# A four-layer graph network: transfers of x and of weights beside the projections, and late scatters dealt over three of them

### What does this kernel compute?

```python
edge_index = jnp.stack([src, dst]); edge_index_t = jnp.stack([src, dst], axis=1)
h = relu(layernorm(x)); x = x + L0(h)   # relu(segment_sum(w * (h @ W0.T)[dst], src) + b)
h = relu(layernorm(x)); x = x + L1(h)   # 8-head attention: q, k, v = h @ W.T + b; softmax over edges; agg @ Wo.T + bo
h = relu(layernorm(x)); x = x + L2(h)   # GAT: xl = h @ W, logits by att_src, att_dst, softmax, sum, layernorm * gamma + beta
h = relu(layernorm(x)); x = x + L3(h)
# L3: messages = relu(concat(h[i], h[j], edge_attr) @ mW1 + mb1) @ mW2 + mb2
#     aggregated = segment_sum(messages, i)
#     h + relu(concat(h, aggregated) @ uW1 + ub1) @ uW2 + ub2
```

### What does the change do?

`LATE` splits the 104 late scatters into 28 in p0, 54 in p1 and 22 in p2. The store of x ahead of the attention is issued by ScalarE at the start of p1 (`beside`), not in a phase of its own. The load of x behind it is cut into 26 single tiles (`arriving`), issued by SyncE in p2 with two in flight; VectorE waits for a tile's arrival in front of `finish`. The weights and rows of the third layer are loaded beside p2 into the room of weights that are no longer used, and the second edge phase gets other rooms of the same total size. Of the eight loads ahead of p5 two stay there; six are issued by ScalarE at the start of p5. The diff also has two places, left out here, where `k.beta` and `k.gamma` are used without `[:, :]`, since they are now views.

```diff
@@ -39,7 +39,7 @@
 EF = E // P
 EB = EF + 1
 REST = E - EF * P
-LATE = (36, 68)
+LATE = (28, 54, 22)
 EN = EB - sum(LATE)
 BUCKETS, DIGITS = 16, 3
 BIG = 1e30
...
@@ -1002,7 +1002,7 @@
 
 @phase
 def project_phase(nc, new_semaphore, k, name, blocks, width, weights, prepare, finish, prepare_on="act", keep=None, store=None,
-                  setup=None, room=None, beside=(), late=None):
+                  setup=None, room=None, beside=(), late=None, arriving=None):
 
 
 
...
@@ -1032,6 +1032,7 @@
         s_step = sem("step")
         s_beside = sem("beside")
         s_late = [sem(f"late{n}") for n in range(8)] if late else None
+        s_arrived = [sem(f"arrived{u}") for u in range(2)]
         s_kept = [sem(f"kept{u}") for u in range(2)]
         s_stored = [sem(f"stored{u}") for u in range(2)]
         stores = len(store(0, slots[:, 0, :])) if store else 0
...
@@ -1088,6 +1089,8 @@
                         dve.wait_ge(s_out, t + 1)
                         if stores and not first:
                             dve.wait_ge(s_stored[u], 16 * stores * i)
+                        if arriving:
+                            dve.wait_ge(s_arrived[u], 16 * (i + 1))
                         finish(chain, t, ps_out[:, u, 0:width], slots[:, u, :], spare[:, u, :, :]).then_inc(s_done, 1)
                 if prepare_on == "dve":
                     for u in range(2):
...
@@ -1124,6 +1127,13 @@
 
             @block.sync
             def _(sp):
+                if arriving:
+                    for t in range(T):
+                        if t >= 2:
+                            sp.wait_ge(s_arrived[t % 2], 16 * (t // 2))
+                        sp.dma_start(*arriving(t)).then_inc(s_arrived[t % 2], 16)
+                    for u in range(2):
+                        sp.wait_ge(s_arrived[u], 16 * (T // 2))
                 if keep:
                     def keeps(i, first):
                         for u in range(2):
...
@@ -2372,14 +2382,15 @@
                     return nc.vector.tensor_tensor(slot[:, 0:2 * D], ps[:, 0:2 * D], k.bvkq[:, 0:2 * D], ALU.add)
                 project_phase(nc, k, "p1", KC, 3 * D, k.wvkq, normed, query_key_value,
                               store=lambda t, slot: [(rows_of(value_key_table, t), slot[:, 0:2 * D])],
-                              late=(EN + LATE[0], EB))
-                load_phase(nc, "s_x1_out", [(x_table.rearrange("(t p) d -> p t d", p=P), k.x[:, :, :])])
+                              late=(EN + LATE[0], EN + LATE[0] + LATE[1]),
+                              beside=[(x_table.rearrange("(t p) d -> p t d", p=P), k.x[:, :, :])])
 
 
                 rooms = [k.x[:, :, :].rearrange("p t d -> p (t d)"), k.wvkq[:, :, :].rearrange("p b d -> p (b d)"),
                          k.w0[:, :, :].rearrange("p b d -> p (b d)"), k.bvkq[:, :], k.b0[:, :]]
                 attend_phase(nc, k, "l1", value_key_table, query, sums1, C ** -0.5, keep_largest=False, rooms=rooms)
-            load_phase(nc, "s_x1_in", [(k.x[:, :, :], x_table.rearrange("(t p) d -> p t d", p=P))])
+            k.w2, k.b2, k.att_dst = k.w0, k.b0, k.wvkq[:, 0, 0:D]
+            k.gamma, k.beta, k.att_src = (k.bvkq[:, n * D:(n + 1) * D] for n in range(3))
             with ExitStack() as layer:
                 inverse = sb("inverse1", [P, T, H], F32, layer)
 
...
@@ -2399,26 +2410,25 @@
                 def add_to_x(step, t, ps, slot, spare):
                     step(nc.vector.tensor_tensor(spare[:, 0, 0:D], ps, k.bo[:, :], ALU.add))
                     return nc.vector.tensor_tensor(tile_ap(k.x, t), tile_ap(k.x, t), spare[:, 0, 0:D], ALU.add)
-                project_phase(nc, k, "p2", KC, D, k.wo, divide, add_to_x, prepare_on="dve", setup=inverses)
+                project_phase(nc, k, "p2", KC, D, k.wo, divide, add_to_x, prepare_on="dve", setup=inverses,
+                              late=(EN + LATE[0] + LATE[1], EB),
+                              arriving=lambda t: (k.x[:, t, :], x_table[t * P:(t + 1) * P, :]),
+                              beside=[(k.w2[:, :, :], a['L2_gnn_W'].rearrange("(o p) i -> p o i", p=P))] + [
+                                  (row, a['L2_gnn_' + n].partition_broadcast(P))
+                                  for row, n in ((k.b2[:, :], 'bias'), (k.gamma, 'gamma'), (k.beta, 'beta'))] + [
+                                  (row, a['L2_gnn_' + n].rearrange("h c -> (h c)").partition_broadcast(P))
+                                  for row, n in ((k.att_src, 'att_src'), (k.att_dst, 'att_dst'))])
             attention.close()
 
 
             norm_stats(nc, k, "n2", k.x)
             with ExitStack() as layer:
                 k.xl = sb("xl", [P, T, D], F32, layer)
-                k.w2 = sb("w2", [P, KC, D], F32, layer)
-                k.b2, k.gamma, k.beta, k.att_src, k.att_dst = (
-                    sb(n, [P, D], F32, layer) for n in ("b2", "gamma", "beta", "att_src", "att_dst"))
-                load_phase(nc, "s_w_layer2", [(k.w2[:, :, :], a['L2_gnn_W'].rearrange("(o p) i -> p o i", p=P))] + [
-                    (row[:, :], a['L2_gnn_' + n].partition_broadcast(P))
-                    for row, n in ((k.b2, 'bias'), (k.gamma, 'gamma'), (k.beta, 'beta'))] + [
-                    (row[:, :], a['L2_gnn_' + n].rearrange("h c -> (h c)").partition_broadcast(P))
-                    for row, n in ((k.att_src, 'att_src'), (k.att_dst, 'att_dst'))])
                 k.of_src, k.of_dst = sb("of_src", [P, T, H], F32, layer), sb("of_dst", [P, T, H], F32, layer)
 
                 def rows_and_logits(step, t, ps, slot, spare):
-                    step.then(nc.vector.tensor_tensor(spare[:, 0, 0:D], ps, k.att_src[:, :], ALU.mult))
-                    step.then(nc.vector.tensor_tensor(spare[:, 1, 0:D], ps, k.att_dst[:, :], ALU.mult))
+                    step.then(nc.vector.tensor_tensor(spare[:, 0, 0:D], ps, k.att_src, ALU.mult))
+                    step.then(nc.vector.tensor_tensor(spare[:, 1, 0:D], ps, k.att_dst, ALU.mult))
                     nc.vector.tensor_copy(slot[:, 0:D], ps)
                     step.wait(1)
                     step.then(nc.vector.tensor_reduce(slot[:, D:D + H], spare[:, 0, 0:D].rearrange("p (h c) -> p h c", h=H),
...
@@ -2433,8 +2443,10 @@
                               store=lambda t, slot: [(rows_of(xl_table, t), slot[:, 0:D + H])])
                 k.of_dst_parts = sb("of_dst_parts", [P, T, 3, H], BF16, layer)
                 sums2 = sb("sums2", [P, T, D + 2 * H], F32, layer)
+                spare_room = sb("spare_room", [P, 7 * D], F32, layer)
                 logit_parts_phase(nc, k)
-                attend_phase(nc, k, "l2", xl_table, k.of_dst_parts, sums2, 1.0, keep_largest=True, rooms=rooms[1:])
+                attend_phase(nc, k, "l2", xl_table, k.of_dst_parts, sums2, 1.0, keep_largest=True,
+                             rooms=[spare_room[:, :], rooms[1][:, D:]])
                 combine_loops_phase(nc, k, sums2)
                 norm_stats(nc, k, "n3", k.xl)
                 norm_of_layer_phase(nc, k)
...
@@ -2472,14 +2484,16 @@
             w_m2, w_u1 = sb("w_m2", [P, HID // P, D], F32, layer), sb("w_u1", [P, HID // P, HID], F32, layer)
             w_u2 = sb("w_u2", [P, HID // P, D], F32, layer)
             b_m2, b_u1, b_u2 = (sb(n, [P, w], F32, layer) for n, w in (("b_m2", D), ("b_u1", HID), ("b_u2", D)))
-            load_phase(nc, "s_update_loads", [
-                (k.x[:, :, :], x_table.rearrange("(t p) d -> p t d", p=P)),
+            load_phase(nc, "s_message_loads", [
+                (w_m2[:, :, :], a['L3_gnn_mW2'].rearrange("(b p) n -> p b n", p=P)),
+                (b_m2[:, :], a['L3_gnn_mb2'].partition_broadcast(P))])
+            update_loads = [
+                (w_u1[:, :, :], a['L3_gnn_uW1'].rearrange("(b p) n -> p b n", p=P)),
+                (b_u1[:, :], a['L3_gnn_ub1'].partition_broadcast(P)),
                 (h3[:, :, :], h3_table.rearrange("(t p) d -> p t d", p=P)),
-                (w_m2[:, :, :], a['L3_gnn_mW2'].rearrange("(b p) n -> p b n", p=P)),
-                (w_u1[:, :, :], a['L3_gnn_uW1'].rearrange("(b p) n -> p b n", p=P)),
                 (w_u2[:, :, :], a['L3_gnn_uW2'].rearrange("(b p) n -> p b n", p=P)),
-                (b_m2[:, :], a['L3_gnn_mb2'].partition_broadcast(P)), (b_u1[:, :], a['L3_gnn_ub1'].partition_broadcast(P)),
-                (b_u2[:, :], a['L3_gnn_ub2'].partition_broadcast(P))])
+                (b_u2[:, :], a['L3_gnn_ub2'].partition_broadcast(P)),
+                (k.x[:, :, :], x_table.rearrange("(t p) d -> p t d", p=P))]
 
             def copy_sums(step, t, u, rows):
                 return nc.scalar.copy(rows, tile_ap(sums3, t))
...
@@ -2488,7 +2502,7 @@
             def messages(step, t, ps, slot, spare):
                 return nc.vector.scalar_tensor_tensor(tile_ap(received, t), b_m2[:, :], degree[:, at(t, 1)], ps,
                                                       ALU.mult, ALU.add)
-            project_phase(nc, k, "p5", HID // P, D, w_m2, copy_sums, messages)
```

(5 more changed lines are left out.)

### What does the profiler show before the change?

One profiled execution on the slowest core, in us unless ns is written; L12 is line 12 of the kernel. 1 busy time (PEld: TensorE's weight loads), 2 busy tenths in 40 slices (PEclk: granted clock), 3 DMA queues, 4 the chain that ended last, 5 costly groups with the idle time before them and its releaser, 6 DMA issues. The chain is left out here.

```text
span 4014.0 us, 62542 instructions
## 1 busy us (share of the span) xinstructions
PE 2966.1 (74%) x11557; PEld 1931.9 (48%) x11603; DVE 2994.7 (75%) x6089; ACT 2093.2 (52%) x4688; POOL 2167.7 (54%) x2219
## 2 busy tenths in 40 slices
PE   4788855555674777777654776773489999999698
PEld 3677733333443565556433444442234444444456
DVE  8999855555544999899785777778668888888445
ACT  3699833333312565566215666662237777777321
POOL 2777577777665666666106777771015555555100
PEclk9899977777787999899886778776699999999899
DMA  4003033333315666666314444442246666665400
GB/s 139 7 15 45 19 99 102 103 105 103 66 55 173 192 193 198 192 190 194 73 42 122 123 122 121 121 120 25 89 128 174 175 179 173 175 179 169 134 0 32
DMA packets 286136, 468.36 MB, mean 117 GB/s; under 512 B 103065, under 2 KB 191487, under 8 KB 285929
## 3 DMA queue, kind: packets, MB, share of 16 engines
q0 software_dynamic: 127360, 355.00, 31.5%
q1 hardware_dynamic: 153605, 101.78, 9.6%
q10 hardware_dynamic: 5102, 10.84, 0.7%
HBM read 425.87 MB, written 41.87 MB: 117 GB/s over the span
## 5 line engine op out<-in xcount | busy, mean ns | idle before, releaser
L2064 POOL DMA_INDIRECT x_nodes<-dst_table,m_idx x440 | 416.5, 947 | 587.1 <-ACT m_idx L2072 296.5
L1310 POOL DMA_INDIRECT l_gathered<-xl_table,l_idx x448 | 465.4, 1039 | 339.8 <-ACT l_idx L1322 191.7
L1310 POOL DMA_INDIRECT l_gathered<-value_key_table,l_idx x448 | 451.1, 1007 | 243.0 <-issue 130.5
L1784 PE MATMUL l_ps_sums<-l_values,l_is_lane 128*128 128x257 f32 x880 | 322.2, 529 | 252.1 <-ACT l_values L1760 251.3
L1177 POOL DMA_INDIRECT l_gathered<-h_table,l_idx x440 | 417.3, 948 | 167.6 <-issue 114.2
L2166 PE MATMUL m_ps_sums<-x_nodes 128*128 128x512 f32 x880 | 466.7, 612 | 9.7 <-ACT x_nodes L2095 4.7
L1446 PE MATMUL l_ps_sums<-l_values,l_is_lane 128*128 128x272 f32 x896 | 348.2, 527 | 103.8 <-DVE sums L1581 48.7
L2153 PE MATMUL m_ps_hidden<-src_parts,m_lane_is 128*128 x880 | 417.3, 556 | 5.0 <-issue 3.6
L554 PE MATMUL ps_place<-place_chunks,place_lanes 128*128 128x440 f32 x1664 | 366.8, 377 | 70.2 <-ACT place_chunks L523 38.1
L1581 DVE TENSOR_TENSOR sums<-sums,l_ps_sums 128x264 f32 (+1 forms) x896 | 377.6, 421 | 48.6 <-PE l_ps_sums L1446 16.4
L1446 PE MATMUL l_ps_sums<-x_nodes 128*128 128x264 f32 x896 | 294.2, 446 | 148.3 <-ACT x_nodes L1333 74.2
(11 more groups left out here) (337 smaller groups left out, 6079.4 us busy)
## 6 DMA issues: line engine op xcount, KB each, us to landing
l_lane_row<-lane_rows_a SPq DMA_DIRECT2D x224, 128.0 KB, 3.5
m_lane_row<-lane_rows SPq DMA_DIRECT2D x88, 160.0 KB, 3.9
l_gathered<-value_key_table,l_idx POOLq DMA_INDIRECT x448, 3.9
l_gathered<-xl_table,l_idx POOLq DMA_INDIRECT x448
l_gathered<-h_table,l_idx POOLq DMA_INDIRECT x440, 2.7
x_nodes<-dst_table,m_idx POOLq DMA_INDIRECT x440, 4.0
value_key_table<-p_slots SPq DMA_DIRECT2D x26, 256.0 KB, 2.0
x_nodes<-x_table SPq DMA_DIRECT2D x2, 3328.0 KB, 12.6
```

The lines of the kernel that those rows point to most:

```text
L1310: pool.indirect_dma_start(gathered[:, c, j, :], None, table, bass.IndirectOffsetOnAxis(idx[:, c, j:j + 1], 0))\
L1784: nc.tensor.matmul(ps_sums[:, G * u + j, 0:width], is_lane[:, u, j, :], values[:, u, j, :], start=True, stop=True).then_inc(s_sums, 1)
L2064: pool.indirect_dma_start(gathered[:, c, :], None, table, bass.IndirectOffsetOnAxis(idx[:, u, j:j + 1], 0))\
```

### How long did it take before?

| what | value |
|---|---|
| time, median of 3 (lowest, highest) | 4015.85 us (4011.61, 4017.92) |
| profiled execution: time, span | 4016.03 us, 4014.0 us |
| mean granted TensorE clock | 0.873 of full |
| busy: PE, DVE, ACT, POOL | 2966.1, 2994.7, 2093.2, 2167.7 us |
| `x_nodes<-x_table`, 3328 KB, 2 times: issue to landing | 12.6 us |
| `x_table<-x_nodes`, 3328 KB, from SyncE: issue to landing | 11.3 us |
| `value_key_table<-p_slots`, 256 KB, 26 times: issue to landing | 2.0 us |
| `rec_b<-late_attr,late_pos` scatters: number, median of one on GpSimd | 104, 958 ns |

### Did it help?

The kernel now needs 1.6% less time.

The changed kernel takes 3946.63 us (median of 4, 3944.14 to 3952.41), the kernel before 4013.73 us (median of 4, 4008.49 to 4017.92, on the same chips). The ratio is 0.9836, with a 95% interval of 0.9818 to 0.9853: 67.1 us less. The profiled execution took 3945.98 us.

What follows compares the result with a forecast made beforehand. Bound by what stands between projections: phases end with their slowest engine, and load or store phases idle all engines. 10 + 24 + 12 + 7.5 + 10 = 63.5 us, less some 2, from 4015.9 gives 3954 us, range 3940 to 3969.

Steps and rivals of the forecast that it cites:

- Eight scatters fewer in p0: First projection: VectorE idled 13.3 us for GpSimd's attribute scatters; at 1.26 us each, eight fewer give back 10 us.
- The wait at the end of p1: Second projection: VectorE idled 29.7 us for late scatters, then the store of x; about 5 us remain, 24 us saved.
- The load of x ahead of p2: The p2 projection began 13.2 us late behind this load; tile by tile it hides, 12 us saved.
- The strongest way to a slower kernel: In p2, 13 pairs of tile loads at 12.6 us each stretch it from about 50 to 164 us; time about 4068 us.
- The 22 scatters moved to p2: In p2 they take 28 us of a stage of about 50 and cost nothing.
- The weights' load ahead of p3: It held ScalarE for 8.9 us ahead of p3; 7.5 us saved.
- Ahead of p5: ScalarE idled 32.8 us; two small loads remain, about 5 us, plus about 13 us of held issues; 10 us come back.
- Transfers that meet: In the first tiles of p1 and p2, transfers that meet cost some 2 us, taken off the sum saved.

### Why was the prediction right?

(p0, p1, p2, p3 and p5 are projections of the 26 row tiles; l1 is the attention's edge phase behind p1.) The main cause of the measured 67.1 us is idle time taken away between the stages: phases in which only a transfer ran, and the tail of a phase in which only GpSimd still scattered. The five gaps that the change touches lost 68.3 us of idle time between the two profiles (97.8 us before, 29.6 after), with the engines' busy times nearly unchanged. Undoing the change part by part gave it back where it had been: with the scatters dealt 36 and 68 again the kernel took 22.9 us more, with the store of x in a phase of its own 15.1 us more, with the load of x ahead of p2 13.1 us more, and with the weights ahead of p3 and p5 25.5 us more. The four sum to 76.6 us, 9.5 above the whole; by their gaps alone they sum to 69.5 us (24.5, 11.7, 12.9 and 20.4). A part of the 9.5 is noise: the time of the changed kernel enters all four differences, and its four executions spread from 3944.1 to 3952.4 us. By means in place of medians the four sum to 72.3 us and the whole is 66.0. The rest lies mostly in stages that no edit touched and was not settled. The forecast was 3954 us, 62 less than 4015.9; measured were 3946.6, 67.1 less than 4013.7. So 2.2 us of the miss of 7.4 come from the time that it started from.

Point by point:

- Eight scatters fewer in p0 were to give back 10 us: the wait behind p0 fell by 10.75 us, from 13.31 to 2.56. Eight scatters at the 1.26 us that was read are 10.1 us; the other 0.65 is that the next phase also began sooner behind the last scatter's end, 4.17 us after 28 scatters and 4.82 after 36.
- The wait at the end of p1 was to lose 24 us and keep about 5: it fell by 25.5 us, and 4.1 remain. Two causes had stood behind one another there, GpSimd's last scatters (9.2 us, and 7.3 until the phase ended) and then the store (11.7 us). With only the scatters put back this wait grew by 13.7 us, with only the store put back by 11.7.
- The load of x ahead of p2 was to hide tile by tile and give back 12 us: 12.85 us of wait went, and p2 grew by 0.2 us. Tile loads landed in 2.1 us in the median, two in flight, ahead of a projection that used one each 1.9 us (50 us for 26). The strongest way to a slower kernel, each pair of tile loads taking the 12.6 us of the whole load, was far from what happened: none of VectorE's waits in p2 was for one.
- The 22 scatters moved to p2 were to cost nothing: nearly right. The last began at 1947.8, and p2 ran to 1969.3; without them p2 was 0.9 us shorter.
- The weights' load ahead of p3 was to give back 7.5 us: it gave 7.8.
- Ahead of p5 only 10 us were to come back, since ScalarE issues six loads itself and would be held for about 13 us: 11.3 us came back. ScalarE stood 12.5 us issuing, 9.0 of it in one issue behind a 3.3 MB load. (The forecast's 9.2 us for one such issue was read behind two loads of 3.3 MB; that one alone would hold the next as long was not shown then.) With the same loads issued by SyncE the kernel took 3935.1 us, 11.6 less than with the change as it is, and p5 itself was no longer (60.1 us against 61.1). That shows that of the 21.4 us which the changed kernel still idles there, 12.5 are the issuing and not the moved bytes. The page "Perfetto Trace Analysis" of the Trainium skill, section "DMA Instruction — HWDGE (DVE, Sync)", says that an issue holds its own sequencer until its descriptors are made. The trace agrees only in part: the issue of the 3.3 MB load itself took 0.46 us, and it was the next one, of 512 KB, that was held for 8.98 us. In "DMA: Bandwidth & Descriptors", section "Rules for kernel authors", the Trainium skill says that spreading transfers over issuing engines saves only issue time; this run agrees, 12.5 us of issue time saved for 11.6 us of kernel.
- Transfers that meet were to cost some 2 us: p1 grew by 0.8, p2 by 0.2, p5 by 0.6 us.

What was mis-sized is small: each term was put 0.3 to 1.5 us too low, 4.8 us together (63.5 forecast, 68.3 in the gaps), most of it at the ends of p1 (4.1 us remained of about 5) and ahead of p5 (12.5 us of issuing, not 13, and the forecast rounded down). Beside these terms, p0 began 2.9 us earlier and l1 was 3.0 us shorter, which nobody foresaw and no run ties to the change, and some 4 us went the other way. That the two nearly cancel is luck.

### What carries over to other kernels?

Where phases end for all engines at once, the price of a load or store phase is its whole issue and landing (11.7 us for the store of x), and it is read off as the idle time ahead of the first instruction behind it; next to a projection of 50 to 80 us the same 3.3 MB cost under 1 us. Where several causes follow one another behind a phase, the idle time is their sum, and each pays in full by itself: here the store moved beside the projection took 11.8 us off the wait with all 68 scatters still in the way (29.7 to 17.9), and 11.7 us with them dealt out.

A transfer moved beside work should be issued by an engine that the stage doesn't need: behind a large transfer even a small issue can hold its engine for 9 us.

### What did the runs show of the hardware?

- An issue is held when a large transfer stands ahead of it, whether ScalarE or SyncE issues. The first three issues ahead of p5 (1 MB, 256 KB, 3.3 MB) took 0.39, 0.53 and 0.46 us on ScalarE, and the fourth, of 512 KB, 8.98 us; on SyncE the fourth took 9.30 us, and 10.49 with all eight in one phase. The last load, 3.3 MB behind one of 128 KB, took 0.72 us to issue on ScalarE and 0.44 on SyncE. In the kernel before, the two loads of 3.3 MB stood first: the first took 0.38 us, the second 6.33, and the 512 KB one behind them 9.17. So in these orders a large load cost its issuer little itself and the hold fell on the next issue; a large load issued last has nothing behind it to hold. What the hold depends on beyond that was not tried.
- From the last scatter's end on GpSimd to the next phase it took longer the more scatters there had been: 4.2 us behind 28 in p0 (1112.2 to 1116.3, changed kernel; 4.2 in four more kernels), 4.8 us behind 36 (1125.3 to 1130.1, before; 4.8 again with the 36 put back), and 7.3 us behind p1's 68 (1229.1 to 1236.5 before; 1230.4 to 1237.7 with the 68 put back). That is some 0.08 us for each scatter. The landing of a late scatter took 2.1 us in the median. Where the rest comes from stays open; it is a part of why that undoing cost 3 us more than expected.
- The edge phase l1, whose instructions no edit touched, took 705 to 710 us from its first VectorE instruction to its last, over the profiles of all seven kernels, and p0 began between 1074.5 and 1078.6 us. The parts of some undoings that their gaps don't explain (3 to 5 us) are of this size, and nothing here says what sets them.
